# Twenty-eight unread products taken out of an eight-core graph stack on Trainium2

## The chip, the cores and the metric

The kernel runs on all 8 NeuronCores of one Trainium2 chip, four on each of its two dies. Every core computes one of the eight batch elements by itself; nothing is exchanged between cores. The metric is the device time in microseconds of the slowest core. Engine names in this text are those of the profile: PE is TensorE's matmul, PEld its weight load, DVE is VectorE, ACT ScalarE, POOL GpSimd.

## What is computed

Four graph layers stand one behind the other, each behind a layer norm and a ReLU, and each added to its input:

```python
h = jnp.maximum(_layernorm(x, axis=-1), 0.0)
x = x + _L0_gnn_ref(h, ..., adj, ...)      # hypergraph attention and a degree-normalised sum over adj
h = jnp.maximum(_layernorm(x, axis=-1), 0.0)
x = x + _L1_gnn_ref(h, adj, ...)           # three steps of: relu([v, adj @ v] @ W1.T + b1) @ W2.T + b2
h = jnp.maximum(_layernorm(x, axis=-1), 0.0)
x = x + _L2_gnn_ref(h, adj, ...)           # graph attention, 8 heads, then an output attention
h = jnp.maximum(_layernorm(x, axis=-1), 0.0)
x = x + _L3_gnn_ref(h, adj, L3_gnn_W)      # (D^-1/2 (adj + I) D^-1/2) @ h @ W.T
```

x has 1024 nodes of 64 features per core, adj is 1024 x 1024. All of it is float32 at the interface.

## The kernel before

The nodes lie in 8 tiles of 128 rows. Feature-major copies (`hT`, `hidT`, `zT`) hold two tiles on 128 partitions, 64 features each. The eight PSUM banks are shared by hand. Every engine has its own instruction list per block, written out in order, and the engines meet only at semaphores; so the order on PE is the order of the calls in the `@block.tensor` functions, and nothing is moved by a scheduler. A float32 product is two matmul instructions in the trace: `unread(3, b)` shows as six rows of line 184.

Layers 0 and 1 are separate blocks with a barrier of all engines between them, at which the semaphores of layer 0 are cleared.

`unread(n, b)` (line 182) issues n products of a 128 x 128 matrix of ones with itself into bank b. Nobody reads them, they wait for nothing themselves, and no semaphore is counted by them. The kernel before calls it 14 times, for 60 products. The calls that matter here are the eight from line 718 on:

- lines 718 and 720, the end of layer 0's list: around `back(3)`, the last transposition (line 695) of the mixed rows, which DVE then adds to x (line 994) and takes statistics of (line 997). The barrier is next.
- line 1094, the start of layer 1: between the small products of weights (lines 1088 to 1091 and 219) and `transpose_pairs` of `hn` (line 188), which waits for DVE's last write of `hn` (line 1197).
- line 1356, in layer 2 between the transposition of the first half of `hn` and the first products of `hT` with `Gbd` (line 1353).
- line 1777, before the scores of the output attention (line 1790).
- lines 1840, 1861 and 1863, the end of layer 2 and the start of layer 3: after the last `values` (line 1810), before `sums_back(1)` (line 1817, which waits for ACT's copy of line 1904); after `rows_turned(0)` (line 188), before `projected(0)` (line 1852, which waits for ACT's line 1924); and after that, before `product` (line 283), which waits for ACT's scaled rows (line 1931).

Behind line 1094, layer 1 runs a long stream on PE: `in_rows` (line 1078), the own product (line 1132) and `neighbour_sum` (line 1103), three times over. Behind line 1863 comes the last long stream, `product` over the eight tiles of `adjT`.

Of the kernel before, what the change touches and what calls it, by code (L numbers as in the profile page):

```python
# [86 lines left out]
def gnn_stack(nc, x, adj_t, adj_n, w0, w1, out):  # L87
# [18 lines left out]
    with life:  # L106
# [75 lines left out]
        def unread(n, b):  # L182
            for _ in range(n):
                nc.tensor.matmul(bank[b][:, 0:P], ones[:, :], ones[:, :], start=True, stop=True)  # L184
# [31 lines left out]
        def squared(hs):  # L216

            for h in hs:
                mm = nc.tensor.matmul(bank[3][:, h * F:(h + 1) * F], wt[:, h, :], wt[:, h, 0:F],
                                      start=True, stop=True)  # L220
            return mm
# [40 lines left out]
        def half_turned(eng, s, i, b, src):  # L262
            eng.wait_ge(s["normal"], i + 1)
            for tt in (2 * i, 2 * i + 1):
                mm = transpose_pair(bank[b], src, tt)
            mm.then_inc(s["turned"], 1)
# [170 lines left out]
        with nc.Block() as block:  # L437
# [74 lines left out]
            def _(eng):  # L512
# [178 lines left out]
                def back(tt):  # L691
                    eng.wait_ge(k_["mixed"], tt + 1)
                    if tt >= 2:
                        eng.wait_ge(k_["added"], tt - 1)
                    nc.tensor.transpose(bank[tt % 2][:, 0:P], mixT[:, columns_of(tt)], ident[:, :])\
                        .then_inc(k_["back"], 1)
# [18 lines left out]
                difference(3)  # L715
                back(2)
                squared(range(2, 4))
                unread(3, 2)
                back(3)
                unread(6, 2)  # L720

            @block.scalar
            def _(eng):
# [359 lines left out]
        with ExitStack():  # L1083
            @block.tensor
            def _(eng):
# [5 lines left out]
                nc.tensor.matmul(bank[6][:, 3 * P:4 * P], b2_rep[:, :], w["w1b"], start=True, stop=True)\  # L1091
                    .then_inc(v_["w12_p"], 1)
                squared(range(4, 6))
                unread(6, 7)
                eng.wait_ge(v_["iv"], 1)
                transpose_pairs(bank[4], hn).then_inc(ln["transposed"], 1)
                squared(range(6, HEADS)).then_inc(v_["squares"], 1)
# [227 lines left out]
        with ExitStack():  # L1325
            @block.tensor
            def _(eng):
# [25 lines left out]
                    return nc.tensor.matmul(bank[4 + h % 4][:, half_columns(i)], Gbd[:, h, :], hT[:, half_columns(i)],  # L1353
                                            start=True, stop=True)
                half_turned(eng, m2_, 0, TURN_BANKS[0], hn)
                unread(2, 5)
                eng.wait_ge(v_["g_out"], 2)
                eng.wait_ge(m2_["added"], 2)
                eng.wait_ge(m2_["ready"], 1)
# [380 lines left out]
        with ExitStack():  # L1740
# [14 lines left out]
            def _(eng):  # L1755
                w_out = w["w_out"].rearrange("d (h f) -> d h f", h=HEADS)

                def joined(i):
                    part, h = divmod(i, HEADS)
                    eng.wait_ge(h_["leaky"], i + 1)  # L1760
                    for par in range(2):
                        mm = nc.tensor.matmul(part_columns(bank[Z_BANK][half(par), :], part), w_out[:, h, :],  # L1762
                                              item_half(leaky[:, i % 4, :], par), start=i == 0, stop=i == ITEMS - 1,
                                              skip_group_check=True)
                    mm.then_inc(h_["joined" if i + 1 < ITEMS else "z"], 1)
                for i in range(0, ITEMS, 2):
# [7 lines left out]
                        features(i + EARLY)  # L1774
                    joined(i)
                    joined(i + 1)
                unread(4, 5)

                def scores(t):
                    tt, par = divmod(t, 2)  # L1780
# [22 lines left out]
                def values(tt, js):  # L1803

                    eng.wait_ge(h_["turned_s"], 2 * tt + 2)
                    eng.wait_ge(h_["turned_v"], 2 * tt + 2)
                    eng.wait_ge(h_["z_natv"], 1)
                    for j in js:
                        for par in range(2):
                            mm = nc.tensor.matmul(bank[7 - tt // 2][half(par), columns_of(tt)], z_nat[:, tile_order[j], :],  # L1810
                                                  PTo[:, par, j, tt, :], start=j == 0, stop=j == T - 1)
                    return mm

                def sums_back(i):
                    eng.wait_ge(h_["oT"], i + 1)
                    for tt in (2 * i, 2 * i + 1):
                        mm = nc.tensor.transpose(bank[i][:, columns_of(tt)], oT[:, columns_of(tt)], ident[:, :])
                    mm.then_inc(h_["back"], 1)
# [18 lines left out]
                    turned(t)  # L1837
                values(2, second)
                values(3, range(T)).then_inc(h_["values"], 1)
                unread(2, 3)  # L1840
                sums_back(1)

                def rows_turned(i):
                    eng.wait_ge(e_["normal"], i + 1)
                    for tt in (2 * i, 2 * i + 1):
                        mm = transpose_pair(bank[4 + i], hn3, tt)
                    mm.then_inc(e_["turned"], 1)

                def projected(i):
                    eng.wait_ge(e_["ready"], i + 1)  # L1850
                    for tt in (2 * i, 2 * i + 1):
                        mm = nc.tensor.matmul(bank[(2, 7)[i]][:, columns_of(tt)], hT3[:, columns_of(tt)], w["w3t"],
                                              start=True, stop=True)
                    mm.then_inc(c_["z"], 1)
# [3 lines left out]
                        mm = adjacency_product(bank[3], z3, q)  # L1858
                    return mm
                rows_turned(0)  # L1860
                unread(2, 3)
                projected(0)
                unread(3, 3)
                eng.wait_ge(h_["adj"], 16 * (T // CHUNK))
                eng.wait_ge(c_["z3_s"], TT)
                product(range(0, 2))
# [465 lines left out]
```

## Time and profile before

| | |
|---|---|
| time, median of 3 runs | 237.33 us (237.03 to 237.75) |
| time of the profiled execution | 236.74 us |
| its span, slowest core (core 3) | 235.2 us |
| spans of the eight cores | 233.0 to 235.2 us |
| mean granted TensorE clock, median of a die's cores | 0.978 and 0.985 |
| busy: PE, PEld, DVE, ACT, POOL | 212.4, 150.5, 167.4, 116.2, 33.3 us |
| PE's share of the chain that ended last | 49% |
| line 184 (unread products), PE | 120 instructions, 17.9 us busy |

The profile is one execution, shown for its slowest core unless another is named. The profiled execution's own time is 1.5 us above its span. "Busy" adds up every instruction's duration, waits in between are idle time. The clock line of the page (PEclk) gives the granted TensorE clock in each fortieth of the span, in tenths of full speed. The chain of waits follows back from the last instruction what released each step.

### The profile page before, as it was taken

How to read it: one execution, taken by the hardware profiler on the slowest of the kernel's cores; microseconds unless marked ns; L12 is line 12 of the kernel's file. 1: busy time of each engine (PE TensorE's matmuls, PEld its weight loads, DVE VectorE, ACT ScalarE, POOL GpSimd, SP SyncE). 2: the span in 40 equal slices, each digit the busy share in tenths (PEclk: the TensorE clock that was granted, in tenths of full speed). 3: DMA queues.
4: the chain of work that ended last, by engine and by line, in shares of the span. 5: the costliest groups of instructions: out<-in, count | busy, mean ns of one | idle time of the engine just before them, and what ended most of it. 6: DMA issues, size and time to landing. Idle time of an engine off the chain costs nothing.

```text
span 235.2 us, 6771 instructions; the slowest of 8 cores (233.0 to 235.2 us)
## 1 busy us (share of the span) xinstructions
PE 212.4 (90%) x2485; PEld 150.5 (64%) x2485; DVE 167.4 (71%) x428; ACT 116.2 (49%) x313; POOL 33.3 (14%) x64
## 2 busy tenths in 40 slices
PE   7878999999987999999989997999899987999881
PEld 7654645677876666667479886777565544678420
DVE  2776858879755698877987686888776668757541
ACT  2431172245241943513545489999965537574300
POOL 6320414866507000000000000000000000000000
PEclk9999679999999999999999999999999999999998
DMA  5999300000000893000000000000039900000001
GB/s 132 292 330 335 139 4 3 6 0 3 3 1 0 142 162 59 0 0 4 1 6 3 3 0 3 1 4 0 3 111 272 329 7 0 3 0 3 0 1 56
DMA packets 2054, 14.23 MB, mean 60 GB/s; under 512 B 224, under 2 KB 224, under 8 KB 736
## 3 DMA queue, kind: packets, MB, share of 16 engines
q1 hardware_dynamic: 1872, 11.64, 15.9%
q0 software_dynamic: 144, 2.10, 5.8%
q8 instruction: 22, 0.36, 0.7%
q14 instruction: 16, 0.13, 0.2%
HBM read 15.57 MB, written 0.26 MB: 67 GB/s over the span
## 4 chain that ended last, share of the span: by engine, by line
PE 49%; DVE 9%; issue 5%; ACT 4%; DVEq 0%; ACTq 0%
PE ps L1103 9%; PE ps L1403 5%; PE ps L1762 3%; PE ps L1810 3%; PE ps L1430 3%; PE ps L1305 3%; PE ps L283 3%; PE ps L1799 3%; ACT adjM L1544 2%; DVE picks L1960 2%; PE ps L1790 2%; PE ps L1447 2%; DVE adjM L1636 2%; PE ps L1078 2%; PE ps L1369 2%
## 5 line engine op out<-in xcount | busy, mean ns | idle before, releaser
L1544 ACT ACTIVATE adjM<-ps,nmax 128x128 f32<-128x128 f32 x64 | 22.7, 381 | 2.1 <-DVE nmax L1628 2.1
L1103 PE MATMUL ps<-adjT,hn 128*64 128x256 f32 x192 | 21.8, 382 | 0.0
L184 PE MATMUL ps<-ones 128*128 128x128 f32 x120 | 17.9, 299 | 2.3 <-POOL ones L454 1.5
L184 PEld LDWEIGHTS ps<-ones 128*128 128x128 f32 x120 | 16.2, 211 | 3.8 <-issue 3.7
L1103 PEld LDWEIGHTS ps<-adjT,hn 128*64 128x64 f32 x192 | 13.3, 137 | 7.4 <-issue 1.0
L1544 ACT ACTIVATION_READ_ACCUMULATOR adjM<-ps,nmax 128x1 f32 x64 | 14.2, 222 | 0.0
L490 POOL TENSOR_TENSOR dd<-dd,beta 128x640 f32<-128x640 f32 x8 | 10.9, 1369 | 22.5 <-DVE beta L941 13.9
L1323 DVE SCALAR_TENSOR_TENSOR picks<-picks 128x512 f32<-128x512 f32 x16 | 10.3, 687 | 3.9 <-PE ps L1762 2.8
L1447 PE MATMUL ps<-ident,adjM 128*128 128x128 f32 x64 | 9.8, 278 | 3.5 <-DVE adjM L1636 3.5
L1315 ACT ACTIVATE picks<-ps,w_s 128x512 f32<-128x512 f32 x16 | 10.1, 684 | 5.4 <-PE ps L1305 4.3
L1628 DVE TENSOR_REDUCE nmax<-ps 128x4 f32<-128x512 f32 x16 | 10.9, 686 | 2.3 <-PE ps L1436 2.3
L1636 DVE TENSOR_TENSOR adjM<-adjM,rz 128x512 f32<-128x512 f32 x16 | 11.1, 692 | 1.7
L497 POOL TENSOR_TENSOR ee<-ee,wgt 128x640 f32<-128x640 f32 x8 | 11.1, 1396 | 4.4 <-DVE ee L935 3.8
L1893 ACT ACTIVATE picks<-picks,ntop 128x1024 f32<-128x1024 f32 x8 | 9.2, 1147 | 4.5 <-DVE ntop L1964 4.4
L1403 PE MATMUL ps<-picks,p 128*64 128x248 bf16 (+1 forms) x192 | 11.0, 273 | 0.0
L1960 DVE CUSTOM_DVE_ANT_0 picks<-ps,adj 128x1024 f32<-128x1024 f32 x8 | 9.8, 1225 | 1.2 <-DVE tick L1958 0.5
L1799 PE MATMUL ps<-ident,picks 128*128 128x128 f32 x64 | 8.6, 277 | 2.2 <-DVE picks L1969 1.3
L1403 PEld LDWEIGHTS ps<-picks,p 128*64 128x64 bf16 x192 | 10.2, 110 | 0.3 <-issue 0.2
L599 PEld LDWEIGHTS ps<-G,sel 64*128 64x128 bf16 x240 | 7.7, 95 | 4.2 <-issue 4.0
L1447 PEld LDWEIGHTS ps<-ident,adjM 128*128 128x128 f32 x64 | 6.8, 141 | 5.5 <-issue 5.5
L1799 PEld LDWEIGHTS ps<-ident,picks 128*128 128x128 f32 x64 | 6.9, 141 | 5.2 <-issue 5.2
L1553 ACT ACTIVATE adjM<-ps 128x512 f32<-128x512 f32 x16 | 9.5, 606 | 1.3 <-PE ps L1447 1.2
(333 smaller groups left out, 483.4 us busy)
## 6 DMA issues: line engine op xcount, KB each, us to landing
adjT<-adj_t SPq DMA_DIRECT2D x8, 1024.0 KB, 13.7
adj<-adj_n POOLq DMA_DIRECT2D x1, 2048.0 KB, 16.9
w_s<-w SPq DMA_DIRECT2D x1, 1701.0 KB, 22.0
w_s<-w SPq DMA_DIRECT2D x1, 704.5 KB, 7.3
w_s<-w SPq DMA_DIRECT2D x1, 257.0 KB, 3.7
xs<-x SPq DMA_DIRECT2D x1, 256.0 KB, 3.4
out<-adj SPq DMA_DIRECT2D x1, 256.0 KB, 3.6
```

What stands on the lines that cost most here:

```text
L184: nc.tensor.matmul(bank[b][:, 0:P], ones[:, :], ones[:, :], start=True, stop=True)
L490: nc.gpsimd.tensor_tensor(dd[:, t % RING, :, :], dd[:, t % RING, :, :], beta[:, t, :].unsqueeze(2).to_broadcast([P, SLOTS, F]), ALU.mult)\
L497: nc.gpsimd.tensor_tensor(ee[:, t, :, :], ee[:, t, :, :], wgt[:, t, :].unsqueeze(2).to_broadcast([P, SLOTS, F]), ALU.mult)\
L1103: mm = nc.tensor.matmul(hid_in[a][half(par), :], hn[:, q, :], adjT[:, q, at:at + HALF // 2], start=False, stop=q == T - 1, skip_group_chec ...
L1323: nc.vector.scalar_tensor_tensor(leaky[:, i % 4, :], cat[:, i % 3, :], 0.01, cat[:, i % 3, :], ALU.mult, ALU.max).then_inc(h_["leaky"], 1)
L1403: mm = nc.tensor.matmul(bank[gather_bank(u)][half(par), 0:8 * cap], part[:, q, :], Sel[:, g0, 0:cap, :], start=q == q0 and j == 0, stop=q ...
L1447: mm = nc.tensor.transpose(bank[4 + par][:, i * P:(i + 1) * P], Pb[:, s % 2, par, i, :], ident[:, :])
L1544: nc.scalar.activation(Pb[:, s % 2, par, i, :], bank[2 * (s % 2) + par][:, i * COLS:(i + 1) * COLS], ACT.Exp, bias=top_g[:, s, par, i:i + ...
L1628: nc.vector.tensor_reduce(top_g[:, s, par, :], bank[2 * (s % 2) + par].rearrange("p (b c) -> p b c", b=WIDE), X, ALU.max, negate=True).the ...
L1636: nc.vector.tensor_tensor(Pb[:, s % 2, par, :, :], Pb[:, s % 2, par, :, :], rz[:, s, par, :].unsqueeze(2).to_broadcast([P, WIDE, COLS]), A ...
L1799: mm = nc.tensor.transpose(bank[4 + j // 4][:, j % 4 * P:(j % 4 + 1) * P], Po[:, t % 2, j * P:(j + 1) * P], ident[:, :])
L1960: nc.vector.tensor_tensor_reduce(U[:, t % 2, :], ps[:, b:b + 2, :].rearrange("p a n -> p (a n)"), adj16[:, t, :], 1.0, -3.0e38, ALU.mult, ...
```

## The change

Eight calls of `unread` go, those from the end of layer 0 on; 3+6+6+2+4+2+2+3 = 28 products, 56 matmul instructions and as many weight loads. The six earlier calls (32 products) stay, and so does the function. Nothing else is edited; later lines only get smaller numbers.

```diff
@@ -715,9 +715,7 @@
                 difference(3)
                 back(2)
                 squared(range(2, 4))
-                unread(3, 2)
                 back(3)
-                unread(6, 2)
@@ -1091,7 +1089,6 @@
                 squared(range(4, 6))
-                unread(6, 7)
                 eng.wait_ge(v_["iv"], 1)
                 transpose_pairs(bank[4], hn).then_inc(ln["transposed"], 1)
@@ -1353,7 +1350,6 @@
                 half_turned(eng, m2_, 0, TURN_BANKS[0], hn)
-                unread(2, 5)
                 eng.wait_ge(v_["g_out"], 2)
@@ -1774,7 +1770,6 @@
                     joined(i + 1)
-                unread(4, 5)
@@ -1837,7 +1832,6 @@
                 values(3, range(T)).then_inc(h_["values"], 1)
-                unread(2, 3)
                 sums_back(1)
@@ -1858,9 +1852,7 @@
                 rows_turned(0)
-                unread(2, 3)
                 projected(0)
-                unread(3, 3)
                 eng.wait_ge(h_["adj"], 16 * (T // CHUNK))
```

The order on PE around the barrier, before (line 695 is `back`, line 219 the squares of weights, the branches are the end and the start of a block, 188 the transpositions of `hn`):

```order
L695 MATMUL ps<-ident,mixT 128x128
L219 MATMUL ps<-w_s 128x64 x2
L184 MATMUL ps<-ones 128x128 x3
L695 MATMUL ps<-ident,mixT 128x128
L184 MATMUL ps<-ones 128x128 x6
L437 UNCONDITIONAL_BRANCH
L1084 UNCONDITIONAL_BRANCH
L1088 MATMUL ps<-w_s 128x128
L1089 MATMUL ps<-w_s 128x128
L1090 MATMUL ps<-w_s 128x1
L1091 MATMUL ps<-w_s,b_rep 128x128
```

```order
L219 MATMUL ps<-w_s 128x64 x2
L184 MATMUL ps<-ones 128x128 x6
L188 MATMUL ps<-ident,hn 128x128 x4
L219 MATMUL ps<-w_s 128x64 x2
L1078 MATMUL ps<-w_s,hT 128x128 x2
```

The same place with the change (old lines 1084, 1088 to 1091 and 1078 are now two or three lower):

```order
L695 MATMUL ps<-ident,mixT 128x128
L219 MATMUL ps<-w_s 128x64 x2
L695 MATMUL ps<-ident,mixT 128x128
L437 UNCONDITIONAL_BRANCH
L1082 UNCONDITIONAL_BRANCH
L1086 MATMUL ps<-w_s 128x128
L1087 MATMUL ps<-w_s 128x128
L1088 MATMUL ps<-w_s 128x1
L1089 MATMUL ps<-w_s,b_rep 128x128
L219 MATMUL ps<-w_s 128x64 x2
L188 MATMUL ps<-ident,hn 128x128 x4
```

The three pieces of line 184 are gone and no other instruction changed its place. The start of layer 3 on PE, before (1810 is `values`, 1817 `sums_back`, 1852 `projected`, 283 `product`):

```order
L1810 MATMUL ps<-picks,Y 64x128 x24
L184 MATMUL ps<-ones 128x128 x2
L1817 MATMUL ps<-ident,Y 128x128 x2
L188 MATMUL ps<-ident,adj 128x128 x2
L184 MATMUL ps<-ones 128x128 x2
L1852 MATMUL ps<-w_s,adj 128x128 x2
L184 MATMUL ps<-ones 128x128 x3
L283 MATMUL ps<-adjT,adj 64x512 x4
```

With the change, the same stretch:

```order
L1805 MATMUL ps<-picks,Y 64x128 x24
L1812 MATMUL ps<-ident,Y 128x128 x2
L188 MATMUL ps<-ident,adj 128x128 x2
L1846 MATMUL ps<-w_s,adj 128x128 x2
L283 MATMUL ps<-adjT,adj 64x512 x4
L188 MATMUL ps<-ident,adj 128x128 x2
L283 MATMUL ps<-adjT,adj 64x512 x2
```

Between the last `values` and `product`, PE keeps the six products that are read.

## Rows read from the trace of the kernel before

**Rows 1.** The page: span, busy of PE and granted clock in 40 slices

```profile
span 235.2 us, 6771 instructions; the slowest of 8 cores (233.0 to 235.2 us)
PE   7878999999987999999989997999899987999881
PEclk9999679999999999999999999999999999999998
```

**Rows 2.** Chain of waits, core 3: start us, us, engine, tile, line

```profile
75.05 0.34 DVE hn L1197
75.53 0.64 PE ps L188 x4
...
216.20 0.64 PE ps L184 x4
```

**Rows 3.** Timeline, core 3, around the barrier: start us, us, engine, line, shape, [idle before]

```profile
69.29 0.30 PE L695 MATMUL ps<-ident,mixT 128*128 128x128 f32 x1
69.43 1.50 PE L184 MATMUL ps<-ones 128*128 128x128 f32 x12
70.35 0.35 DVE L997 BATCH_NORM_STATS2 ln_six<-xs 128x6 f32<-128x64 f32 x2
...
73.72 1.56 PE L184 MATMUL ps<-ones 128*128 128x128 f32 x12
...
76.99 0.68 PE L1078 MATMUL ps<-w_s,hT 128*128 128x128 f32 x4 [0.45 <-ACT hT L212]
```

**Rows 4.** Timeline, core 3, start of layer 3

```profile
216.13 0.71 PE L184 MATMUL ps<-ones 128*128 128x128 f32 x4
216.29 0.38 ACT L1904 ACTIVATE Y<-ps 128x256 f32<-128x256 f32 x1 [0.40 <-PE ps L1810]
...
218.59 0.83 PE L184 MATMUL ps<-ones 128*128 128x128 f32 x6
...
219.92 1.94 PE L283 MATMUL ps<-adjT,adj 128*64 128x512 f32 x8 [0.50 <-ACT adj L1931]
```

**Rows 5.** Stretches of core 3: busy us and instructions by engine, PEclk, DMA, GB/s

```profile
68.20:75.50 7.30, 5.54 (x46) 5.02 (x46) 4.53 (x24) 2.15 (x4) 3.18 (x9) 1.00 0.00 1
216.20:219.90 3.70, 3.05 (x22) 2.56 (x23) 2.57 (x12) 1.69 (x6) 0.00 (x0) 1.00 0.00 0
76.90:105.40 28.50, 28.41 (x244) 18.96 (x244) 23.64 (x65) 13.86 (x25) 0.00 (x0) 1.00 0.48 75
219.90:228.40 8.50, 8.48 (x40) 2.94 (x40) 3.29 (x11) 0.68 (x2) 0.00 (x0) 1.00 0.00 1
192.00:196.00 4.00, 2.19 (x14) 1.16 (x12) 3.63 (x10) 2.93 (x6) 0.00 (x0) 1.00 0.00 0
```

**Rows 6.** The same for line 184 alone (PE and PEld)

```profile
68.20:75.50 7.30, 3.95 (x30) 3.62 (x30) 1.00 0.00 1
216.20:219.90 3.70, 2.08 (x14) 1.72 (x14) 1.00 0.00 0
```

**Rows 7.** Stretches of core 1

```profile
70.40:73.80 3.40, 1.97 (x18) 1.81 (x18) 1.53 (x11) 0.88 (x3) 1.70 (x5) 1.00 0.00 0
73.80:77.20 3.40, 3.40 (x19) 3.40 (x18) 1.48 (x6) 0.17 (x1) 2.75 (x8) 0.50 0.00 0
```

**Rows 8.** Timeline, core 1, the same place in the program

```profile
73.50 2.58 PE L184 MATMUL ps<-ones 128*128 128x128 f32 x12
75.88 1.06 PE L188 MATMUL ps<-ident,hn 128*128 128x128 f32 x4
...
77.78 0.68 PE L1078 MATMUL ps<-w_s,hT 128*128 128x128 f32 x4 [0.25 <-ACT hT L212]
```

**Rows 9.** Core 3 in layer 0: a stream at each clock, and a stretch

```profile
19.86 1.08 PE L283 MATMUL ps<-adjT,hWi 128*64 128x512 f32 x4
...
27.09 1.97 PE L283 MATMUL ps<-adjT,hWi 128*64 128x512 f32 x4
```

**Rows 10.** Stretch of core 3 at the lower clock

```profile
27.00:32.00 5.00, 5.00 (x17) 0.86 (x17) 3.83 (x10) 1.36 (x2) 2.44 (x2) 0.50 0.00 0
```

## The prediction

> **What bounds the kernel now.** I read the page first, its 40 slices before its totals: PE is busy in seven to ten tenths of nearly every slice up to the last two, and its clock line stands at full but for slices 5 and 6 [rows 1]. So the kernel is one long dependent chain in which PE does half of the work, and TensorE's clock matters in all the stretches where PE has no idle time. Second, the chain of waits around the eight calls, to see whether an unread product stands in it: at the barrier and in layer 1 it doesn't (DVE's write of `hn`, line 1197, releases the transposition), while at 216.20 it does, with 0.64 us [rows 2]. Third, the timelines of those places, which decide whether that is real [rows 3, 4]. Last, tables by stretch: how much of PE's work beside the long streams is unread work [rows 5, 6], and what the granted clock did in other cores at the same place [rows 7].
>
> **Direct gain, place by place.** In the trace twelve instructions of line 184 take 1.50 us, six products, 0.25 us each [rows 3]; the 28 removed would be 7 us if they stood on the path. They hardly do.
>
> At the barrier PE's last unread product ends at 70.93 (69.43 + 1.50), DVE's last statistics at 70.70 (70.35 + 0.35) [rows 3]. The barrier waits for both, so at most 0.23 us is won and DVE is late next. `back(3)` starting earlier wins nothing: it ends at 69.59 (69.29 + 0.30), and DVE's statistics of that pair start only at 70.35 [rows 3]. I take 0.1 us.
>
> In layer 1 the six products run 73.72 to 75.28 and `hn` is written at 75.39 (75.05 + 0.34) [rows 2, 3]. They are hidden by DVE's layer norm: 0.
>
> At 216.20 the chain names line 184, but PE's next read product, line 1817, waits for ACT's copy of line 1904, which ends at 216.67 (216.29 + 0.38) [rows 4], and takes over at 216.84 (216.20 + 0.64) [rows 2], 0.17 us behind it. The unread products only fill that wait: 0. The six instructions at 218.59 end at 219.42, half a microsecond before `product`, which waits for ACT's line 1931, at 219.92 [rows 4]. Also 0. The remaining calls (lines 1356 and 1777) stand in the same way in front of products that wait for ACT's or DVE's copies; each could hide 0.1 us at most. Bounds for all direct effects: 0 to 0.5 us gained, taken 0.1.
>
> **What the clock does.** This is the term that decides. Between the end of layer 0 and the first stream of layer 1 (68.20 to 75.50) PE issues 46 matmul instructions, and 30 of them are unread [rows 5, 6]; 16 short ones remain in 7.3 us, and for three microseconds and more up to the barrier's end there is one transposition. The trace shows how near the edge the place stands already: core 1, with the same program, had 18 instructions and 1.97 us of PE work between 70.4 and 73.8, unread ones among them, and then its granted clock was 0.50 for 3.4 us, 1.2 GHz in place of 2.4; core 3 kept 2.4 GHz there [rows 5, 7]. With two thirds of that work gone I expect every core to fall, somewhere from 69.5 to 73.
>
> Its price has two parts. First, before the stream: on core 1 it is 1.90 us from the transpositions of line 188 to the first product of line 1078 (75.88 to 77.78), on core 3 it is 1.46 (75.53 to 76.99): 0.44 us more [rows 2, 3, 8]. Core 1 also lost time because its unread products took 2.58 us in place of 1.56 and held the transposition up [rows 3, 8]; that part goes with the change, as DVE is then what is waited for. Second, in the stream: from 76.9 to 105.4 PE is busy for 28.41 of 28.50 us [rows 5], so nothing hides a slower PE. Four products of line 283 take 1.08 us at one clock and 1.97 at the other [rows 9], so each microsecond at 1.2 GHz in a full stream loses about half a microsecond. How long it lasts is the uncertain part. Lower bound: core 1's 3.4 us ended before its stream began, so nothing. Above: in layer 0 core 3's clock was still 0.50 through 27 to 32 us, with PE busy the whole time [rows 10], and the 7 of slice 6 of the page (29.4 to 35.3) is 0.50 for some three fifths of it, to about 32.5 [rows 1]: 5.2 to 5.4 us from the start of that stream at 27.09 [rows 9]. I take 5.2. The new layer 1 comes from a longer and emptier stretch than core 1's, so I go by this one: 5.2 / 2 = 2.6 us. Sum at this place 0.44 + 2.6 = 3.0 us, bounds 0.4 and about 4.
>
> At the start of layer 3, from 216.20 to 219.90, 22 instructions become 8 (14 are unread [rows 5, 6]), then `product` runs 8.5 us with PE busy for 8.48 [rows 5]. Eight short instructions in 3.7 us are fewer than core 1's 18 in 3.4 us before its fall. Against it: dense `values` stand right before and `product` right behind, and in 192 to 196 only 14 instructions, 2.19 us of work, left the clock full [rows 5]. The cores fell at different times in one execution, so I expect some of the eight to be caught and others not; only the slowest counts, and the spans lie within 2.2 us of each other. Price on a core that is caught: a stretch like core 1's 3.4 us [rows 7], of which some 0.8 lies before `product`, so 2.6 / 2 = 1.3 us. Bounds 0 and 3. I take it as happening on a core that ends late.
>
> Lines 1356 and 1777 remove four and eight instructions between streams that are dense on both sides; I expect the clock to stay and cost them at 0, with the 3.4 / 2 = 1.7 us of a caught core as upper end.
>
> The Trainium skill, page "TensorE: Matmul & The Clock Gate", section "What's actually happening", says that half clock is the default state and activity is what releases it; the same section holds the penalty of such a ramp to be under 1% of a typical kernel's span. By that rule the whole change would cost less than an estimated 2.4 us. Core 1's row of the half clock agrees with the first sentence, and the second is the third case below.
>
> **Sum.** -0.1 + 3.0 + 1.3 = +4.2 us on the profiled execution's 236.74 us, 240.9 us. Its time was 0.6 us under the median of the three runs; the same +4.2 on 237.33 us gives 241.5 us. That is the prediction.
>
> **Rivals.**
> 1. Only the barrier place falls, the start of layer 3 stays at 2.4 GHz thanks to the dense work on both sides: -0.1 + 3.0 = +2.9, 240.2 us. For it speaks the stretch 192 to 196 [rows 5].
> 2. A short fall only: the clock is back when the stream of layer 1 begins or soon after, as on core 1 [rows 7, 8]. 0.44 and up to 0.7 us more in the stream: +1.0, 238.3 us. Against it: core 1 had its unread products in that stretch.
> 3. Not slower: the clock doesn't move, because the 16 instructions left and the chain's other work suffice, as 46 did for core 3 and 18 in 3.4 us did not for core 1 [rows 5, 7]. Then only the barrier's 0.1 to 0.2 us remains as a gain, 237.1 us. It decides if the granted clock at 70 to 77 stays 1.00 on the cores that end last.
> 4. Longer: the clock, once down, stays down through the half-width stream of line 1103 (64 of 128 columns), or the last stream loses more than one such stretch: 3 us more than the sum, 244 us and above.
>
> **How the numbers follow.** Forecast (both places) 0.46, rival 1 0.28, rival 2 0.13, rival 3 0.05, rival 4 0.08. Its own range, from the bounds, is 240.3 to 243.0 us. The range that should hold the time 8 times in 10 leaves out rival 3, part of rival 2 and most of rival 4: 238.6 to 243.4 us. The bound between change and no change is 0.3% or 0.7 us, about what a measurement of this kernel can tell. Rival 3 is split between faster (0.02) and same (0.03), rival 2's low end adds 0.02 to same; slower has 0.93.
>
> **What would show it.** In the new profile the clock line shows a dip in slices 12 to 14 on every core, 1.2 GHz until about 82 us; the stretch from the first product of line 1078 (new line 1076) to the end of layer 1 is 2 to 3 us longer than 28.5 us; the barrier and the layer norm behind it keep their length to 0.2 us. Some cores show a second dip around 220 us and a `product` stream 1.3 us or more longer. Everything between 106 and 216 keeps its length. The prediction is wrong if the granted clock stays full at 70 to 77, if the stream absorbs the dip, or if another stretch between 106 and 216 dips.

## The result and the profile after

| | before | after |
|---|---|---|
| time, median of 20 runs each | 237.19 us (236.54 to 239.71) | 238.96 us (236.8 to 240.3) |
| time of the profiled execution | 236.74 us | 239.14 us |
| span, slowest core | 235.2 us (core 3) | 237.6 us (core 2) |
| spans of the eight cores | 233.0 to 235.2 us | 233.6 to 237.6 us |
| granted clock, mean of a core | 0.977 to 0.985 | 0.944 to 0.967 |

The ratio is 1.0069 with a 95% interval of 1.0052 to 1.0086: 1.8 us slower. The forecast was 4.2 us slower. The direction is as said and the time lies inside the stated range; the size of the change is less than half of what was said.

The page after, for [rows 1]:

```profile
span 237.6 us, 6658 instructions; the slowest of 8 cores (233.6 to 237.6 us)
PE   7969999999966999998999998989899787997791
PEclk9998769999995699999999999999999999999797
```

The clock line has a dip in slices 13 and 14 (71.3 to 83 us) that it did not have, and a smaller one in slice 38. Layer 0 had a dip before too.

The timeline of core 2 around the barrier, for [rows 3] (start us, us, engine, line, shape, [idle before]):

```profile
70.32 0.30 PE L695 MATMUL ps<-ident,mixT 128*128 128x128 f32 x1 [0.83 <-DVE xs L992]
73.27 0.64 DVE L160 BATCH_NORM_AGGREGATE ln_two<-ln_six 128x2 f32<-128x6 f32 x8 [1.53 <-PEq L104]
73.27 0.76 PE L1086 MATMUL ps<-w_s 128*128 128x128 f32 x2 [2.65 <-PEq L104]
...
76.43 1.09 PE L188 MATMUL ps<-ident,hn 128*128 128x128 f32 x4 [0.37 <-DVE hn L1194]
...
78.36 1.20 PE L1076 MATMUL ps<-w_s,hT 128*128 128x128 f32 x4
79.34 1.06 PE L1129 MATMUL ps<-hT,w_s 128*128 128x256 f32 x2
```

One transposition stands in three microseconds, as forecast, and DVE is what PE now waits for (line 1194, the old 1197). From the transpositions to the first product of the stream it is 78.36 - 76.43 = 1.93 us where core 3 before needed 1.46. The stretches of the same core tell why, and when the clock came back (busy us and instructions of PE, PEld, DVE, ACT, POOL, then granted clock, DMA, GB/s, for [rows 5]):

```profile
71.50:81.50 10.00, 7.77 (x32) 7.19 (x32) 3.72 (x20) 4.56 (x11) 4.45 (x12) 0.50 0.26 43
81.90:105.90 24.00, 24.00 (x210) 15.87 (x209) 21.36 (x54) 10.54 (x19) 0.00 (x0) 1.00 0.37 67
218.00:222.00 4.00, 1.60 (x10) 1.26 (x12) 2.79 (x13) 1.80 (x7) 0.00 (x0) 0.94 0.00 0
222.00:224.50 2.50, 2.50 (x8) 0.53 (x5) 0.90 (x3) 0.19 (x1) 0.00 (x0) 0.50 0.00 0
225.00:231.00 6.00, 6.00 (x30) 2.29 (x30) 2.19 (x6) 0.38 (x1) 0.00 (x0) 1.00 0.00 1
```

At the barrier TensorE ran at 1.2 GHz for ten microseconds. The clock record of the trace has it back at 2.4 GHz at 81.6, 3.2 us after the stream began at 78.36. At the start of layer 3 it fell at 221.5. The stream there, for [rows 4]:

```profile
219.86 0.68 PE L1846 MATMUL ps<-w_s,adj 128*128 128x128 f32 x4 [0.63 <-ACT adj L1916]
221.71 3.52 PE L283 MATMUL ps<-adjT,adj 128*64 128x512 f32 x8 [1.17 <-ACT adj L1923]
```

Eight instructions of `product` take 3.52 us, where they took 1.94 [rows 4]. All eight cores fell at the barrier (from 68.4 to 71.3 us, back from 78 to 82), and five of the eight at the start of layer 3. Before, only core 1 fell at one of these two places, at the barrier.

A third change was not in the forecast. PE used to stand still once inside a run of 128 short products in layer 2 (line 1338, now 1335), for no reason but "issue". The first fence is core 3 before, the second core 2 after:

```profile
117.27 1.85 PE L1338 MATMUL ps<-picks,adjM 128*32 128x62 bf16 x112
120.13 0.41 PE L1338 MATMUL ps<-picks,adjM 128*32 128x62 bf16 x16 [1.01 <-issue]
```

```profile
120.20 2.12 PE L1335 MATMUL ps<-picks,adjM 128*32 128x62 bf16 x128
```

And the store of the result, with the DMA queue that brings instructions. First before, core 3, then after, core 2 (the last number of the store is the time from issue to landing in us):

```profile
q8 instruction: 22, 0.36, 0.7%
...
out<-adj SPq DMA_DIRECT2D x1, 256.0 KB, 3.6
```

```profile
q8 instruction: 21, 0.34, 0.6%
...
out<-adj SPq DMA_DIRECT2D x1, 256.0 KB, 2.7
```

The account by stage, from the timelines of all cores. "Start" is the first product of layer 1 (line 1088, now 1086), "step 1" from there to the first product of the second step, "stall" the stretch in layer 2 that holds the 128 short products, "product" the last stream, "tail" what follows its small products up to the last instruction. The stages not listed differ by 0.1 us at most, in the means and on this pair of cores.

| us | start | step 1 | stall | product | tail | span |
|---|---|---|---|---|---|---|
| before, core 3 (slowest) | 72.4 | 14.2 | 6.9 | 10.2 | 6.9 | 235.2 |
| after, core 2 (slowest) | 73.3 | 16.2 | 5.7 | 11.8 | 6.0 | 237.6 |
| difference | +0.9 | +2.0 | -1.2 | +1.6 | -0.9 | +2.4 |
| mean of eight cores, difference | -0.6 | +1.7 | -0.8 | +0.9 | -0.4 | +1.0 |

The two clock terms are 3.6 us on the slowest core, and the stall and the tail give 2.1 back. The start of layer 1 moves by some microseconds from core to core in either kernel (70.5 to 72.9 before, 70.2 to 73.3 after), so the 0.9 us there is the choice of core and no effect of the edit. The mean start of 72.1 us before is high by chance as well: two kernels below whose layer 0 is untouched show 71.2 and 71.4.

### The profile page after: what moved, and what is told of

Its sections match the earlier page's. It is cut to its first block, busy times and chain, and to the rows that moved or that the text cites. A ratio compares the mean times of both kernels' runs of the same rounds, so it can differ in the third digit from the quotient of the medians.

```text
span 237.6 us, 6658 instructions; the slowest of 8 cores (233.6 to 237.6 us)
## 1 busy us (share of the span) xinstructions
PE 212.2 (89%) x2428; PEld 149.6 (63%) x2429; DVE 166.8 (70%) x428; ACT 116.5 (49%) x313; POOL 33.9 (14%) x64
## 3 DMA queue, kind: packets, MB, share of 16 engines
q1 hardware_dynamic: 1872, 11.64, 15.1%
## 4 chain that ended last, share of the span: by engine, by line
PE 48%; DVE 7%; ACT 6%; issue 5%; DVEq 0%; ACTq 0%
PE ps L1100 9%; ACT adjM L1540 5%; PE ps L1399 5%; PE ps L283 4%; PE ps L1758 3%; PE ps L1805 3%; PE ps L1302 3%; PE ps L1794 3%; PE ps L1426 2%; DVE picks L1952 2%; PE ps L1076 2%; PE ps L1785 2%; PE ps L1365 2%; PE ps L1350 2%; PE ps L1411 1%
## 5 line engine op out<-in xcount | busy, mean ns | idle before, releaser
L1540 ACT ACTIVATION_READ_ACCUMULATOR adjM<-ps,nmax 128x1 f32 x64 | 14.2, 223 | 0.0
L184 PE MATMUL ps<-ones 128*128 128x128 f32 x64 | 11.7, 350 | 2.3 <-POOL ones L454 1.6
L184 PEld LDWEIGHTS ps<-ones 128*128 128x128 f32 x64 | 10.9, 259 | 3.2 <-issue 3.2
L1399 PEld LDWEIGHTS ps<-picks,p 128*64 128x64 bf16 x192 | 10.2, 110 | 0.3 <-issue 0.2
```

The lines of the kernel that those rows point to most:

```text
L1399: mm = nc.tensor.matmul(bank[gather_bank(u)][half(par), 0:8 * cap], part[:, q, :], Sel[:, g0, 0:cap, :], start=q == q0 and j == 0, stop=q ...
L1540: nc.scalar.activation(Pb[:, s % 2, par, i, :], bank[2 * (s % 2) + par][:, i * COLS:(i + 1) * COLS], ACT.Exp, bias=top_g[:, s, par, i:i + ...
```

## The experiments

All are measured against the kernel before, on the same chip; traces are of one execution each. Line numbers in the diffs are those of the kernel before.

**The barrier alone.** Three calls removed.

```diff
-                unread(3, 2)      # line 718
-                unread(6, 2)      # line 720
-                unread(6, 7)      # line 1094
```

> Only the three calls around the barrier go (15 of the 28 products, lines 718, 720, 1094). Theory A, the clock: every core falls to 1.2 GHz between 68 and 73 us and the stretch from the first product of layer 1 to its second step is 1.3 to 2.8 us longer than 13.6 us; the start of layer 3 stays as before (10.2 us from line 1852 to the last small product). PE's stall of 0.4 to 1.0 us in the 112th product of line 1338 goes, as 60 instructions fewer stand ahead of it. Time about 1.2 us above the kernel before, 238.4 us. Rival B: the clock costs nothing here because a wait absorbs it; then 237.1 us or less. Rival C: the stall hangs on the call of line 1356 and stays; then 239.0 us.

239.06 us against 236.81, ratio 1.0097 (1.0066 to 1.0128). All cores fell; core 0:

```profile
70.50:80.50 10.00, 7.68 (x31) 7.20 (x32) 3.72 (x20) 4.46 (x10) 4.45 (x12) 0.50 0.26 47
```

Step 1 took 16.1 to 16.6 us (14.1 to 14.2 before on seven cores), `product` stayed at 10.2, and the stall was gone as well. So the stall goes without the other 13 products. Over all executions the mean span of a core rose by only 0.3 us, and so did the slowest span, and yet the time rose by 2.3: this program's time stands 3.2 to 3.8 us above its slowest span, where it is 1.5 or 1.6 us in the kernel before and after. The times of this kernel therefore can't be set against the change's 1.8; its spans can. By the spans, the barrier place costs 0.3 us net of the stall and the tail, where the forecast for it on its own (rival 1) was 2.9 us.

**The start of layer 3 alone.**

```diff
-                unread(2, 3)      # line 1840
-                unread(2, 3)      # line 1861
-                unread(3, 3)      # line 1863
```

> Only the three calls at the start of layer 3 go (7 products, lines 1840, 1861, 1863). Theory A: some cores of an execution fall around 220 us and take 1.5 us more from line 1852 to the end of the last stream, others none; as the slowest core counts, the median is 0.8 to 1.5 us above before, 238.0 to 238.7 us; the stall in line 1338 stays at 0.4 to 1.0 us. Rival B: the dense streams on both sides keep the clock, 237.2 us.

238.24 us against 236.81, ratio 1.006 (1.0036 to 1.0085). Six of the eight cores were caught. One of them, core 5, and core 3, which was not:

```profile
218.00:224.50 6.50, 5.74 (x14) 1.44 (x14) 1.74 (x10) 1.30 (x6) 0.00 (x0) 0.50 0.00 0
```

```profile
216.00:220.00 4.00, 2.83 (x15) 1.10 (x16) 2.36 (x12) 1.33 (x6) 0.00 (x0) 1.00 0.00 0
```

`product` took 10.2 us on two cores, 11.6 to 11.8 on five, 13.0 on core 5. The price of a caught core is 1.4 to 1.7 us, with one at 2.8. The stall stayed behind the 112th product. Two of the caught cores, 0 and 1, had also fallen at the barrier, as core 1 did before, with a step 1 of 15.1 us. This place by itself costs 238.24 - 236.81 = 1.4 us of time, and 1.3 us of the slowest span.

**The two middle calls alone.**

```diff
-                unread(2, 5)      # line 1356
-                unread(4, 5)      # line 1777
```

> Only the calls of lines 1356 and 1777 go (6 products). Theory A: the clock stays at 2.4 GHz at both places and nothing else changes, 237.2 us; the stall of 0.4 to 1.0 us in line 1338 stays or shrinks a little, as only 8 of the instructions ahead of it go. Rival C: the stall hangs on these instructions and goes, 236.6 us. Rival D: the clock falls at 187 us too, then up to 1.7 us more.

236.48 us, ratio 0.9983 (0.9962 to 1.0004), no difference. The clock kept 2.4 GHz at both places (three cores fell at the barrier for 3.4 us, as core 1 did before). But the stall moved; core 0:

```profile
117.06 1.95 PE L1338 MATMUL ps<-picks,adjM 128*32 128x62 bf16 x116
119.64 0.36 PE L1338 MATMUL ps<-picks,adjM 128*32 128x62 bf16 x12 [0.64 <-issue]
```

Four instructions fewer ahead of it (line 1356), and PE stands still four products later. The place is fixed by the number of instructions from the program's start, not by the work that is done there. Counted in the trace, 1411 to 1413 matmul instructions of PE stand ahead of it in the kernel before, in this one and in every one that follows in which PE stands still for "issue" in layer 2. And in each of them, wherever the stall is longer than 0.35 us, PE goes on 1.3 to 1.6 us after the end of the last packet of the instruction queue q8. So it seems to be instructions that PE waits for; nothing here tests that by itself.

**Narrow products: the instructions kept, the work removed.** All eight calls stay, with one column each.

```diff
+        def narrow(n, b):
+            for _ in range(n):
+                nc.tensor.matmul(bank[b][0:1, 0:1], ones[:, 0:1], ones[:, 0:1], start=True, stop=True)
...
-                unread(6, 7)
+                narrow(6, 7)
```

> All eight calls stay with their number of instructions, but each product is 1 x 1 in place of 128 x 128 (one weight column, one moving column). Theory A (what counts for the clock is work in the array, what counts for the stall is the number of instructions): the clock falls at the barrier on every core and at 220 us on some, as with the change, and the stall in line 1338 stays at 0.4 to 1.0 us, so the time is that of the change or up to 0.7 us more, 239.0 to 239.7 us. Rival B: PE's instruction count keeps the clock up, then 237.2 us. Rival C: the stall went because PE came later and its instructions had more time to arrive; then it is gone here too, 239.0 us.

239.39 us, ratio 1.012 (1.0076 to 1.0164). The twelve instructions of line 1094 take 0.44 us in place of 1.56, and the clock falls as if they were not there; core 4:

```profile
74.63 0.44 PE L188 MATMUL ps<-ones 128*1 128x1 f32 x12
```

```profile
70.50:79.50 9.00, 7.50 (x42) 7.00 (x43) 3.35 (x17) 3.92 (x10) 4.46 (x12) 0.50 0.17 29
```

The stall did not move; core 0:

```profile
117.53 1.89 PE L1342 MATMUL ps<-picks,adjM 128*32 128x62 bf16 x112
120.39 0.41 PE L1342 MATMUL ps<-picks,adjM 128*32 128x62 bf16 x16 [0.98 <-issue]
```

This tells the two effects apart at the barrier: there the clock hangs on the work of the unread products, the stall on their number. At the start of layer 3 it does not come out so. The seven narrow products of that place are 14 instructions and 0.8 us of PE work on core 4, and the clock stayed at 2.4 GHz on all eight cores there, with `product` at 10.2 us, where it fell on five and on six of eight without them. What keeps the clock at that place is open. Five of the cores also had the long landing of the store (3.4 to 4.1 us) and 22 packets on the instruction queue. The kernel pays for all the instructions and still falls at the barrier, and is the slowest relative to before.

**Only line 1094, then only lines 718 and 720.** Which half of the barrier's products keeps the clock?

```diff
-                unread(6, 7)      # first kernel
```

```diff
-                unread(3, 2)      # second kernel
-                unread(6, 2)
```

> Only the call of line 1094 goes (6 products, 12 instructions, at the start of layer 1 behind the barrier). Theory A, work in the array holds the clock up: with nine products left ahead of the barrier and none behind it the clock still falls on most cores, at 72 to 77 us, and layer 1 up to its second step takes 1 to 2 us more than 14.1 us; PE's stall in the run of 128 products of line 1338 moves from the 113th to the 125th product (12 instructions fewer ahead) and stays. Time 238.0 us, between 237.3 and 239. Rival: what matters is only the work ahead of the barrier; then 237 us and layer 1 unchanged.

> Only the calls of lines 718 and 720 go (9 products, 18 instructions, ahead of the barrier). Theory A: the clock falls on most cores at 69 to 73 us and the six products of line 1094 then run at 1.2 GHz and hold the transpositions up, so layer 1 up to its second step takes 1 to 2.5 us more than 14.1 us; the stall in line 1338 moves from the 113th to past the 128th product and no longer shows. Time 238 us, between 237.3 and 239.3. Rival: what matters is only the work behind the barrier; then 236.7 us.

237.77 us, ratio 1.0031 (1.0007 to 1.0055), and 237.95 us, ratio 1.0027 (1.0003 to 1.005). Without line 1094 all eight cores fell, but late, around 74 to 78, and for some 3.4 us; core 0 before and in the fall:

```profile
71.70:76.00 4.30, 2.53 (x20) 2.29 (x20) 2.91 (x16) 1.30 (x4) 4.30 (x12) 1.00 0.00 0
76.50:79.00 2.50, 2.50 (x10) 2.32 (x11) 0.42 (x1) 2.45 (x6) 0.00 (x0) 0.50 0.58 105
```

Step 1 took 15.3 to 15.8 us, and the stall stood behind the 124th product, twelve later for twelve instructions fewer. Without lines 718 and 720 all fell early (68 to 71) and were back at 75.9 to 78.4. Then the remaining unread products did harm; core 4:

```profile
75.60 2.67 PE L184 MATMUL ps<-ones 128*128 128x128 f32 x12
78.10 0.60 PE L188 MATMUL ps<-ident,hn 128*128 128x128 f32 x4
```

At 1.2 GHz the six products take 2.67 us and hold the transpositions up, as on core 1 before [rows 8]. Step 1 was 15.5 to 16.7 us. The stall was gone from the run of short products; two cores had one of 0.4 and 0.6 us behind it, in line 1374. Either half alone costs 1.2 to 2.5 us in step 1, both together 1.3 to 2.8: the effects don't add. A set of unread products that spans a gap is worth what it is as a whole.

**Wide products.** If the work counts and the number costs, fewer and wider products should have the clock without the stall.

```diff
+        def wide(n, b):
+            for _ in range(n):
+                nc.tensor.matmul(bank[b], ones[:, :], ones[:, :].unsqueeze(1).to_broadcast([P, 4, P]),
+                                 start=True, stop=True)
...
-                unread(6, 7)
+                wide(3, 7)
```

The other calls became 1, 3, 1, 1 and 2 wide products in place of 3, 6, 2, 2 and 3; the two middle calls are left out.

> The calls around the barrier and at the start of layer 3 stay, but with fewer and wider unread products (512 moving columns in place of 128: 1, 3, 3, 1, 1 and 2 of them for 3, 6, 6, 2, 2 and 3), and the calls of lines 1356 and 1777 go. Theory A: the array works more of the same time, so the clock stays at 2.4 GHz at the barrier and at 220 us on every core; 20 matmul instructions fewer ahead of line 1338 put the stall past the run of 128 products. Layer 1 up to its second step 14.1 us, the stretch with the stall 5.7 us in place of 6.3 to 6.9. Time 0.6 to 1.2 us below the kernel before, 236.0 us. Rival: one instruction of 512 columns does no more for the clock than one of 128; then the clock falls as with the change, 238.5 us.

239.44 us, ratio 1.0085 (1.0059 to 1.0111). The clock stayed full on seven cores at the barrier and on all at the start of layer 3, and the stall was gone from the run of short products. But the products were too long; core 0:

```profile
74.21 2.79 PE L188 MATMUL ps<-ones 128*128 128x512 f32 x6
76.84 0.60 PE L193 MATMUL ps<-ident,hn 128*128 128x128 f32 x4
```

Three of 512 columns take 2.79 us, 0.9 us each, where six of 128 took 1.56. They overran the wait that was to hide them: step 1 was 15.0 us on those seven cores (16.7 on core 4, which fell and was the slowest), `product` 10.6. They were sized too long, and so this kernel doesn't show what the idea is worth.

**Wide products in layer 0 as well**, where the clock is at 1.2 GHz for some microseconds in every kernel.

```diff
+                wide(1, 6)        # after line 561
+                wide(2, 6)        # after line 601
+                wide(1, 6)        # after line 606
```

> The kernel with the wide products, and four more of them in layer 0, where before the clock fell between 15 and 33 us on every core: one while PE waits for the ranks, two while it waits for the split of G, one behind the first slot scores. Theory A: the fall at 25 us goes or comes on fewer cores; it costs PE 1 us of added work and gains up to 2 to 3 us where PE alone sets the pace there, so layer 1 starts at 70 to 71 us in place of 70.5 to 72.9 and the time is 1 to 2 us below that of the kernel with the wide products, 234.5 us. Rival: the added products stand on the path and the half clock there cost little; then 0.5 to 1 us above it.

239.81 us, ratio 1.0094 (1.0065 to 1.0123). The fall was nearly gone; core 4 before and core 4 of this kernel over the same stretch:

```profile
15.00:34.00 19.00, 16.53 (x268) 9.51 (x269) 12.21 (x46) 5.38 (x17) 2.47 (x2) 0.82 0.55 187
```

```profile
15.00:34.00 19.00, 18.49 (x355) 10.84 (x355) 13.15 (x47) 4.11 (x9) 2.61 (x3) 1.00 0.58 200
```

And layer 1 began later, at 72.7 to 74.9 us, where before it was 70.5 to 72.9. A full clock line is no gain in itself: here it was bought with more than it gave back. With twelve instructions fewer than before ahead of the run of short products, its stall came back, on core 4 behind the 124th product again.

**The instruction count alone, twice.** The 18 products of the first call (line 514) become 9 of 256 columns: the same work with 18 instructions fewer. Once with the middle calls left out, once as the only edit.

```diff
+        def twice_as_wide(n, b):
+            for _ in range(n):
+                nc.tensor.matmul(bank[b][:, 0:2 * P], ones[:, :], ones[:, :].unsqueeze(1).to_broadcast([P, 2, P]),
+                                 start=True, stop=True)
...
-                unread(18, 7)
+                twice_as_wide(9, 7)
```

> The kernel before with two edits: its first eighteen unread products (line 514, while the inputs are loaded) become nine with 256 moving columns, which issue 18 matmul instructions fewer for the same work in the array, and the calls of lines 1356 and 1777 go. Theory: the clock is as before everywhere, and as 22 instructions fewer stand ahead of line 1338, PE's stall would fall behind the 134th product of a run of 128 and no longer shows: the stretch with it takes 5.7 us in place of 6.3 to 6.9; the store of the result lands in 2.6 to 3.1 us on every core. Time 0.6 to 1.0 us below the kernel before, 236.2 us. Rival: the stall goes only where the clock was low on the way; then it stays and the time is 0.3 us below.

> The first of those two edits alone: nine unread products with 256 moving columns for the first eighteen, everything else as before. Theory: 18 instructions fewer put the stall behind the 130th product, so it no longer shows, 0.4 to 1.0 us less in that stretch, and the time is 0.5 us below the kernel before, 236.5 us. Rival: the stall stays where it was, 237.1 us.

239.75 us, ratio 1.0098 (1.0072 to 1.0125), and 238.0 us, ratio 1.0045 (1.0014 to 1.0076). Both lost the stall in line 1338. But there is a second one in layer 0, with 205 or 206 matmul instructions ahead of it. Before, that was in line 588, where it shows on cores 4 and 6; eighteen instructions fewer put it into line 604, a place that counts. The idle times by releaser, core 4 before (us, times, longest):

```profile
PE ps L588 <- issue: 0.7, 1, 0.7
```

Core 2 of the first of the two, and core 4 of the second:

```profile
PE ps L604 <- issue: 2.4, 1, 2.4
```

```profile
PE ps L604 <- issue: 1.0, 1, 1.0
```

It is 0.8 to 2.4 us on seven cores of either kernel. So an instruction removed early moves every later stall, and not always to where it is cheap. The time of the first of the two also stood 2.9 to 3.7 us above its slowest span.

**The barrier alone, again**, on another chip, to see whether its time above the span was chance.

> The kernel without the three calls around the barrier once more. Its time had been 239.06 us with a slowest span of only 235.7 us on average, 3.3 us apart where the other kernels have 1.3 to 1.6. If that is a property of this program, it shows again: 239.0 us. If it was that chip or that loading, the time is 1.4 us above the spans, 237.1 us.

239.45 us, ratio 1.0094 (1.0065 to 1.0123), again 3.2 to 3.9 us above the slowest span. It belongs to that program.

**Half as many products at the barrier.** 14 of the 15 products become 7 of 256 columns, line 1356 and 1777 go, the start of layer 3 stays as before. That is 26 matmul instructions fewer, 18 of them ahead of the run of short products, at the same work at the barrier.

```diff
-                unread(3, 2)
+                twice_as_wide(1, 2)
+                unread(1, 2)
                 back(3)
-                unread(6, 2)
+                twice_as_wide(3, 2)
...
-                unread(6, 7)
+                twice_as_wide(3, 7)
```

> The unread work around the barrier stays the same in array time but is issued in half the instructions: 14 of its 15 products become seven with 256 moving columns (lines 718, 720, 1094; a 256-column product takes 0.46 us where two of 128 take 0.50), and the calls of lines 1356 and 1777 go; layer 0 up to line 718 and layer 3 are as before. 18 matmul instructions fewer stand between layer 0 and the run of 128 products. Theory: the clock is as before, at most one to three cores with a stretch at 1.2 GHz around 74 us; PE's stall goes past the 130th product and no longer shows; the store lands in 2.6 to 3.1 us on every core. Time 0.6 to 1.0 us below the kernel before, 236.2 us. Rival: the stall turns up at another dense run behind it, then 0.3 us below; or the time around the span grows, as it did for two of the programs, then 1.5 us above.

236.33 us against 237.07, ratio 0.9974 (0.9952 to 0.9996). Core 4:

```profile
74.86 1.51 PE L188 MATMUL ps<-ones 128*128 128x256 f32 x6
76.66 0.63 PE L193 MATMUL ps<-ident,hn 128*128 128x128 f32 x4 [0.29 <-DVE hn L1203]
...
118.42 2.12 PE L1344 MATMUL ps<-picks,adjM 128*32 128x62 bf16 x128
```

```profile
68.00:82.00 14.00, 11.22 (x77) 8.77 (x78) 7.53 (x29) 7.29 (x15) 4.46 (x12) 1.00 0.23 38
```

Three products of 256 columns fill the wait with 1.51 us as six of 128 did with 1.56, and DVE still is what ends it. The clock stays at 2.4 GHz, the 128 short products run unbroken, step 1 is 14.1 to 14.2 us on all eight cores, `product` 10.2 and the tail 6.0 to 6.2. Over all executions the mean span of a core falls by 0.8 us, from 234.15 to 233.37. The time is 0.7 us under the kernel before, and the interval is clear of 1 by a little only; against the changed kernel's ratio of 1.0069 it is about 2.3 us. What the wider products add to that is not shown: the kernel that only lacks the two middle calls has 0.9983 (0.9962 to 1.0004), which can't be told from this one, and its mean span falls by 0.6 us. In the traces the store lands early in both, and of the 0.7 us that the stall gives back here 0.4 is lost again behind the run of short products.

## Why the prediction was right and wrong

**The barrier's direct gain, 0.1 us: right.** DVE's first layer-norm instruction waits 1.53 us for the barrier where core 0 before shows this:

```profile
71.47 0.64 DVE L160 BATCH_NORM_AGGREGATE ln_two<-ln_six 128x2 f32<-128x6 f32 x8 [1.66 <-PEq L104]
```

1.66 - 1.53 = 0.13 us, and it is 1.66 on all eight cores before and 1.53 on all eight after.

**Every core falls at the barrier: right.** All eight did, from 68.4 to 71.3 us, a little earlier than the 69.5 to 73 that was said. The kernel of narrow products shows that at this place the missing work is the cause, since with the same number of instructions it falls too.

**Before the stream, 0.44 us: right.** 1.93 - 1.46 = 0.47. From the first product of layer 1 to the stream it is 5.1 us on every core after, 4.6 on seven cores before.

**In the stream, 2.6 us: this term was mis-sized.** It was taken from layer 0, where 5.2 us of a full stream passed before the clock was back [rows 9, 10]. On core 2 the clock was back 3.2 us after the stream began, and step 1 lost 2.0 us in all, 0.5 of them ahead of the stream: 1.5 us. Over the cores step 1 lost 1.3 to 2.8 us, 1.7 in the mean. The rule that each microsecond at 1.2 GHz in the stream loses about half a microsecond held on all eight cores: the clock came back 1.7 to 4.9 us after the stream began (2.8 in the mean), and the stream lost 0.8 to 2.35 us, 0.48 or 0.49 for each of those microseconds. What was wrong is how much of the half clock would lie in the stream. It lasted longer than the 5.2 us, 10.2 us on six cores and 6.8 on two, but most of it was over when the stream began: on core 2 it started at 71.3 and the stream at 78.4. In layer 0 on core 3 it started at 25.5, only 1.6 us ahead of the stream at 27.09. Core 4 alone came near the forecast, with 4.9 us, but it had reached layer 1 early (70.5 us) and was not the slowest. Why a stretch at half clock lasts 6.8 us on one core and 10.2 on another is open. And one core of the kernel before paid already: step 1 took 15.2 us on core 1 against 14.1 to 14.2 on the others, so what the change adds to a kernel's slowest core is less than its full price.

**The start of layer 3, 1.3 us: right, a little small.** A caught core paid 1.4 to 1.6 us, five of eight were caught, and core 2, the slowest, was one of them, at 1.6: of its 3.4 us at half clock only 0.2 lay before `product`, where 0.8 was taken. That both places meet on a core that ends late was taken for granted in the sum; the cores that were not caught (0, 3 and 7) ended at 233.6 to 234.4.

**Lines 1356 and 1777, 0: right for the clock.** Removed alone they change nothing in the time that can be measured.

**"Everything between 106 and 216 keeps its length": this step failed.** The stall in line 1338, 0.4 to 1.0 us on every core, went, because it stands at a fixed number of instructions and 34 are now missing ahead of it. It was in the trace of before as "issue", and I read the stretch for its clock alone. It gives back 0.8 us in the mean, 1.2 on the pair of slowest cores.

**The tail was not in the forecast.** The store of the result lands in 2.7 to 3.1 us where it took 2.8 to 3.7; with it the tail is 0.4 us shorter in the mean, 0.9 on the pair of slowest cores. Landings above 3.2 us came only in the two kernels with the full number of instructions, before and the narrow one. The 22nd packet on the instruction queue is not the reason: the kernels of the start of layer 3 alone and of lines 718 and 720 alone had it on their slowest core too, and landed in 3.0 us. The cause is open.

**The sum, by its own terms** for the slowest core: -0.1 + 0.5 + 1.5 + 1.6 = 3.5 for the priced terms against 4.2 said, then -1.2 and -0.9 for the two that were not priced, and +1.0 for the place at which that core came to layer 1 (the +0.9 of the table, which holds the barrier's -0.1): 3.5 - 1.2 - 0.9 + 1.0 = 2.4 us, what the profiled pair shows. The median of 20 runs is 1.8 us up. The miss is thus one term too large by 1.1 us and two gains left out. The range that the prediction calls its own, 240.3 to 243.0 us, doesn't come out of its bounds either: those (0 to 0.5 gained, 0.4 to 4 and 0 to 3 lost) add up to 237.2 to 244.3 us even without the 1.7 us that it gives the middle calls as upper end, and the measured time lies in that.

**The rivals.** The half clock was no short fall that was over when the stream began or soon after (rival 2), the start of layer 3 did fall (rival 1), the clock did move (rival 3), and it came back before the half-width stream had run for long (rival 4). Rival 2's 238.3 us is near the measured time, but that is luck: it comes to it by other terms than its own.

Of the rule of the Trainium skill, page "TensorE: Matmul & The Clock Gate", section "What's actually happening", that the ramp costs under 1% of a span: the whole change costs 0.7% (0.5 to 0.9), 1.8 us against the 2.4 us that the prediction estimated from it, which agrees. So does each of the two falls on the slowest core, 2.0 and 1.6 us of 237.6, 0.9% and 0.7%. Together they are 1.5%, and the time shows less because two other things became shorter.

## What to carry to other kernels

Unread products that keep TensorE's clock through a gap have two prices of their own, the time they take if the wait is shorter than they are, and the instructions they add; so size them by the measured wait. Fewer and wider ones can keep the clock too: here 256 columns at half the count did at the barrier, with no time won or lost that the measurement can tell from the kernel without the two middle calls, and 512 columns overran. Before pricing a removal or an insertion, look for "issue" stalls everywhere behind it, since in these kernels they stood at a fixed instruction number and moved with every edit ahead. And price a fall of the clock at each place for each core, by how much of it lies in a stretch without idle time: what counts is how much more the slowest core pays than it paid before.

## What the hardware showed

- PE stands still in a run of short products (17 ns each) for 0.4 to 1.0 us with "issue" as the only reason, always after the same number of instructions, 1411 to 1413 matmuls of PE by the trace: behind the 112th product at full count, the 116th with 4 fewer ahead, the 124th with 12 fewer, past the run with 18 or more fewer. A second such place, after 205 or 206 matmuls in layer 0, cost 0.7 us on two cores before and 0.8 to 2.4 us once it stood in line 604. At both, PE went on 1.3 to 1.6 us after the end of a packet of the instruction queue.
- A granted clock of 0.50 was not one length: 3.4 us on most caught cores of layer 3 and 6.8 on one, 6.8 or 10.2 us at the barrier with the change. Each microsecond of it in a stream without idle time cost 0.47 to 0.49 us, on all 32 cores of four traces (the change, the barrier alone on two chips, the narrow products). Cores with the same program fell at times that differ by 3 us.
- Removing either half of the unread products around one gap makes every core fall, at 68 to 71 us without the first half and at 74 to 78 without the second.
- Fourteen 1 x 1 matmul instructions at the start of layer 3 stood where the clock stayed at 2.4 GHz on eight of eight cores; without any it fell on five and on six of eight. Thirty such instructions around the barrier did not keep it on one core.
- Float32 products with 128 weight columns at 2.4 GHz took 0.25 us with 128 columns, 0.50 with 256 and 0.9 with 512, two instructions each.
- The time around the span was 1.5 or 1.6 us in most kernels and 2.9 to 3.9 in two of them, on two chips for one. Nothing in the profiles tells why.
